# A gated graph network on eight cores: the first segment by passes, group 1's statistics in one block, one weight half added by its DMA

## The chip, the cores and the metric

The kernel runs on one Trainium2 chip, on 8 cores that each take an eighth of the batches and exchange nothing. The time is device microseconds (us) of the slowest core, and the figure of a kernel is the median of its runs.

## What is computed

```
h = max(layernorm(x), 0)                      # x: 32 batches of 256 x 256, layernorm over the last axis
repeat 3 times:
    a_in = a_out = adj @ h                    # per batch
    av = concat([a_in, a_out])
    z  = sigmoid(av @ W3.T + b3 + h @ U3.T + bu3)
    r  = sigmoid(av @ W4.T + b4 + h @ U3.T + bu3)
    hv = tanh(av @ W5.T + b5 + (r*h) @ U5.T + bu5)
    h  = (1-z)*h + z*hv
return x + h
```

W3, W4 and W5 are 256 x 512. Both halves of `av` are the same, so each of them acts as the sum of its two 256 x 256 halves.

## The kernel before, in words

A core has 4 batches, in two groups of two. A group is 512 rows (two batches of 256 rows) by 256 features. The kernel goes through 6 segments, group 0 and group 1 in turns, three steps each. In a segment TensorE works through: the aggregate `adj @ h` into `ps_a`, the product with U3 into `ps_r`, W4 on top of it (`r_product`, from which ScalarE makes r), W5 into `ps_h`, W3 minus W4 on top of `ps_r` (`z_product`, matrix W34), and U5 times r*h on top of `ps_h`. From segment 1 on, the aggregate of a segment is put inside the U3 product.

Every operand is split into a rounded part (`_hi`, written by ScalarE) and the rest (`_lo`, written by VectorE), and every product is three matmuls: hi by hi, hi by lo, lo by hi (`triple`, lines 313 to 315). A matmul has 128 x 128 weights and 512 moving columns, 256 in the first segment's aggregate and U3 product, which go batch by batch.

There is no scheduler: each engine has its own program, its order is the order of the code, and semaphores join them. What the prediction speaks of:

- **SyncE** (lines 240 to 251) issues all loads on one queue: x of group 0 in three parts, adj, U3, W4, W5, the biases, W3, x of group 1, U5, the bias rows.
- **VectorE** (from line 778) runs for group 0: statistics of batch 0 (`statistics` L656, `mean_variance` L662, `variance_eps` L667), normalising (`normalise_first` L681), `split_first` L687, the rest of adj (`split_matrix` L719), the turned state's rest (`split_turned` L701), then the same for batch 1, whose statistics stand behind `split_turned(0, 0)`. Then the sums of the halves of W4, W5 and W3 (`sum_halves` L707), their rests, the rest of the aggregate (`split_a` L724), `difference` L713, and, between them, the statistics of group 1. In segment 1 it makes the new state of group 0 (`make_delta` L742 to `make_blocks` L759) and splits group 1's aggregate, both in the order of the loop over segments.
- **ScalarE** rounds (`round_matrix` L511, `round_first` L516, `round_turned` L536, `round_a` L547) and does the sigmoids and tanhs. In the first segment it makes group 1's normalised x and rounds it in one instruction.
- **GpSimd** raises the variance to the power -0.5 (`inverse_root` L296), three times: batch 0, batch 1, group 1.
- **TensorE** turns a batch with four 128 x 128 transposes (`turn` L354), then `first_aggregate`, six matmuls of ones that nobody reads (`BRIDGE`, L439), `first_u3`, the same for batch 1 without the six, then W4, W5, W34 and U5 of segment 0, the turns of group 1, its aggregate, and segment 1.

Segment 0's waits on TensorE stand ahead of whole blocks: both parts of U3 and of the turned state ahead of `first_u3`, and both parts of W4 and of the aggregate ahead of `r_product`. In the segment loop, TensorE's W4 product of each half k waits for that half of the aggregate's rest:

```
for k in range(KC):
    pe.wait_ge(a_split, KC * s + k + 1)
    for o in range(KC):
        mm = product(ps_r, W4, o, a_hi, a_lo, k, False, k == KC - 1)
```

Of the kernel before, what the change touches and what calls it, by code (L numbers as in the profile page):

```python
# [13 lines left out]
P = 128  # L14
# [5 lines left out]
BRIDGE = 6  # L20
# [8 lines left out]
def gnn_kernel(nc, x, adj_t, weights, bias_cols_in, bias_rows_in, out):  # L29
# [21 lines left out]
    with ExitStack() as ctx:  # L51
# [15 lines left out]
        w_nat = {k: sb(f"{k}_nat", [P, 2 * KC, D]) for k in ("w3", "w4", "w5")}  # L67
# [60 lines left out]
        loaded = {k: sem(f"{k}_loaded") for k in ("adj", "u3", "w4", "w5", "w3", "u5", "bias")}  # L128
# [110 lines left out]
        def _(sp):  # L239
# [11 lines left out]
            sp.dma_start(bias_rows[:], bias_rows_in).then_inc(loaded["bias"], 16)  # L251
# [30 lines left out]
        def _(pool):  # L282
# [27 lines left out]
        def _(pe):  # L310
# [27 lines left out]
            def aggregate_group(s):  # L338

                pe.wait_ge(a_split, KC * s)  # L340
                for c in range(KC):
                    if s >= GROUPS:

                        pe.wait_ge(nat_split, KC * (s - GROUPS) + c + 1)
                    for b in range(GB):
                        mm = aggregate(s % GROUPS, c, b)
                    mm.then_inc(agg_done, 1)
# [10 lines left out]
            def first_aggregate(b):  # L358

                half = slice(b * N, (b + 1) * N)  # L360
                pe.wait_ge(mat_hi_ready, ADJ + 1)
                for m in range(NCH):
                    i = b * NCH + m

                    pe.wait_ge(first_split, i + 1)
                    for c in range(KC):
                        cols = slice(c * P, (c + 1) * P)

                        pe.matmul(ps_a[:, c, half], nat_hi[0][:, i, cols], mat_hi[:, ADJ, m, :],
                                  start=i == 0, stop=False, skip_group_check=True)  # L370
                        pe.matmul(ps_a[:, c, half], nat_lo[0][:, i, cols], mat_hi[:, ADJ, m, :],
                                  start=False, stop=False, skip_group_check=True)
                pe.wait_ge(mat_ready, ADJ + 1)
                for c in range(KC):
                    for m in range(NCH):
                        mm = pe.matmul(ps_a[:, c, half], nat_hi[0][:, b * NCH + m, c * P:(c + 1) * P],
                                       mat_lo[:, ADJ, m, :], start=False, stop=b == GB - 1 and m == NCH - 1,
                                       skip_group_check=True)
                    if b == GB - 1:
                        mm.then_inc(agg_done, 1)  # L380

            def first_u3(b):

                half = slice(b * N, (b + 1) * N)
                pe.wait_ge(hT_split, b + 1)
                for o in range(KC):
                    cols = slice(o * P, (o + 1) * P)
                    for k in range(KC):
                        triple(ps_r[:, o, half], mat_hi[:, U3, k, cols], mat_lo[:, U3, k, cols],
                               hT_hi[0][:, k, half], hT_lo[0][:, k, half], b == 0 and k == 0, False)  # L390
# [534 lines left out]
```

## Time and profile before

| | us |
|---|---|
| median of 3 runs | 122.32 (122.08 to 122.39) |
| the profiled execution | 121.99 |
| its span on the slowest core (core 5) | 120.4 |
| spans of the other cores | 120.1 to 120.3 |
| TensorE busy | 112.7 (94%) |
| VectorE busy | 82.2 (68%) |
| ScalarE busy | 60.8 (51%) |
| GpSimd busy | 7.4 (6%) |

The profile is of one execution. Its span runs from the first to the last instruction on a core; the execution's own time is 1.6 us more than the longest span. Times in the profile count from the span's start. TensorE's busy time is that of pipelined matmuls, of which the next starts before the last has ended, so that the distance of their starts is what a matmul costs.

### The profile page before, as it was taken

To read this page: it belongs to the slowest core of one execution; us is meant where nothing else is said; L and a number is where in the kernel's file an instruction comes from. 1 tells how busy PE (TensorE), PEld (TensorE's weight loads), DVE (VectorE), ACT (ScalarE), POOL (GpSimd) and SP (SyncE) were. 2 spreads that over 40 slices of the span, in tenths; PEclk is the share of its full clock that TensorE was granted. 3 is DMA by queue.
4 is the path that set the end of the run, shared out by engine and by line. 5 is a ranking of instruction groups with operands and counts; after the bars stand their busy time and mean duration, and the time that the engine had idled before them with its cause. 6 is when DMAs were issued, how large, how long until landed. Compare 5 with 4: busy or idle time off the path is not lost.

```text
span 120.4 us, 1950 instructions; the slowest of 8 cores (120.1 to 120.4 us)
## 1 busy us (share of the span) xinstructions
PE 112.7 (94%) x587; PEld 95.1 (79%) x587; DVE 82.2 (68%) x150; ACT 60.8 (51%) x100; POOL 7.4 (6%) x16
## 2 busy tenths in 40 slices
PE   4978989999999999999999999999999999999960
PEld 3756977888988888988888978888988889888960
DVE  0468799974999807988419698159787088846672
ACT  3152593599656547166373258272564561176050
POOL 4202000300000000000000000000000000000530
PEclk9999999999999999999999999999999999999997
DMA  2999900000004520025400107300225100255404
GB/s 68 156 276 311 315 10 8 0 3 0 0 0 178 124 52 0 0 87 141 113 7 5 63 29 180 79 0 0 87 101 143 25 0 0 90 144 118 170 21 163
DMA packets 9516, 9.83 MB, mean 82 GB/s; under 512 B 1185, under 2 KB 7073, under 8 KB 9506
## 3 DMA queue, kind: packets, MB, share of 16 engines
q1 hardware_dynamic: 9074, 9.45, 27.3%
q10 hardware_dynamic: 432, 0.26, 0.8%
q8 instruction: 5, 0.08, 0.3%
q14 instruction: 5, 0.04, 0.1%
HBM read 6.04 MB, written 3.67 MB: 81 GB/s over the span
## 4 chain that ended last, share of the span: by engine, by line
PE 82%; DVE 6%; issue 4%; DMA 2%; POOL 1%; ACT 1%; DVEq 1%; ACTq 0%; POOLq 0%
PE ps_r L313 14%; PE ps_r L315 14%; PE ps_r L314 14%; PE ps_h L314 9%; PE ps_h L315 9%; PE ps_h L313 9%; PE ps_a L313 4%; PE ps_a L314 4%; PE ps_a L315 4%; DMA x_in<-dram_x 2%; POOL rstd L296 1%; DVE stats L656 1%; DVE hT_lo L701 1%; DVE normed L681 1%; DVE nat_lo L687 1%
## 5 line engine op out<-in xcount | busy, mean ns | idle before, releaser
L313 PE MATMUL ps_r<-a_hi,mat_hi 128*128 128x512 f32 x48 | 19.1, 398 | 0.0
L315 PE MATMUL ps_r<-a_hi,mat_lo 128*128 128x512 f32 x48 | 19.0, 397 | 0.0
L314 PE MATMUL ps_r<-a_lo,mat_hi 128*128 128x512 f32 x48 | 19.0, 395 | 0.0
L775 DVE TENSOR_TENSOR nat_lo<-moved,nat_hi 128x512 fp32r<-128x512 f32 x8 | 5.2, 688 | 15.7 <-ACT nat_hi L589 15.7
L547 ACT ACTIVATE a_hi<-ps_a 128x512 fp32r<-128x512 f32 x12 | 7.1, 599 | 15.7 <-PE ps_a L315 15.6
L569 ACT ACTIVATE z<-ps_r,bias_z 128x512 f32<-128x512 f32 x12 | 8.2, 689 | 11.6 <-PE ps_r L315 11.6
L313 PE MATMUL ps_r<-hT_hi,mat_hi 128*128 128x512 f32 (+1 forms) x28 | 10.4, 373 | 1.1 <-DVE mat_lo L719 0.5
L313 PE MATMUL ps_a<-mat_hi,nat_hi 128*128 128x256 f32 x40 | 11.4, 284 | 0.0
L315 PE MATMUL ps_a<-mat_hi,nat_lo 128*128 128x256 f32 x40 | 11.3, 281 | 0.0
L314 PE MATMUL ps_a<-mat_lo,nat_hi 128*128 128x256 f32 x40 | 11.2, 281 | 0.0
L555 ACT ACTIVATE r<-ps_r,bias_r 128x512 f32<-128x512 f32 x12 | 8.2, 689 | 6.0 <-PE ps_r L315 6.0
L313 PEld LDWEIGHTS ps_r<-a_hi,mat_hi 128*128 128x128 f32 x48 | 9.0, 188 | 2.3 <-issue 0.3
L315 PEld LDWEIGHTS ps_r<-a_hi,mat_lo 128*128 128x128 f32 x48 | 9.0, 188 | 2.2
L314 PEld LDWEIGHTS ps_r<-a_lo,mat_hi 128*128 128x128 f32 x48 | 9.1, 189 | 2.1
L724 DVE TENSOR_TENSOR a_lo<-ps_a,a_hi 128x512 fp32r<-128x512 f32 x12 | 8.2, 689 | 3.3 <-ACT a_hi L547 3.3
L314 PE MATMUL ps_r<-hT_lo,mat_hi 128*128 128x512 f32 (+1 forms) x28 | 10.1, 362 | 0.0
L315 PE MATMUL ps_r<-hT_hi,mat_lo 128*128 128x512 f32 (+1 forms) x28 | 10.1, 362 | 0.0
L731 DVE TENSOR_TENSOR rh<-r,hT 128x512 f32<-128x512 f32 x12 | 8.1, 690 | 2.9 <-ACT r L555 2.8
L561 ACT ACTIVATE rh_hi<-rh 128x512 fp32r<-128x512 f32 x12 | 7.5, 634 | 2.6 <-DVE rh L731 2.3
L736 DVE TENSOR_TENSOR rh_lo<-rh,rh_hi 128x512 fp32r<-128x512 f32 x12 | 8.1, 690 | 0.8 <-ACT rh_hi L561 0.2
L306 POOL TENSOR_TENSOR kept<-x_in,zh_less_h 128x256 f32<-128x256 f32 x4 | 2.8, 735 | 88.4 <-DVE zh_less_h L863 88.4
L314 PE MATMUL ps_h<-a_lo,mat_hi 128*128 128x512 f32 x20 | 8.0, 398 | 0.0
(114 smaller groups left out, 247.6 us busy)
## 6 DMA issues: line engine op xcount, KB each, us to landing
bounce<-blocks SPq DMA_DIRECT2D x10, 256.0 KB, 2.0
moved<-bounce SPq DMA_DIRECT2D x38, 64.0 KB, 2.3
w_nat<-dram_w SPq DMA_DIRECT2D x3, 512.0 KB, 8.3
u_nat<-dram_u SPq DMA_DIRECT2D x2, 256.0 KB, 7.8
x_in<-dram_x SPq DMA_DIRECT2D x1, 512.0 KB, 9.2
dram_out<-y_out SPq DMA_DIRECT2D x1, 512.0 KB, 3.2
dram_out<-y_out SPq DMA_DIRECT2D x3, 128.0 KB, 2.0
x_in<-dram_x SPq DMA_DIRECT2D x2, 128.0 KB, 2.5
```

The lines of the kernel that those rows point to most:

```text
L306: nc.gpsimd.tensor_tensor(kept[:, i], x_in[1][:, i], zh_less_h[:, i], ALU.subtract).then_inc(kept_ready, 1)
L313: pe.matmul(dst, st_hi, mv_hi, start=first, stop=False, skip_group_check=True)
L314: pe.matmul(dst, st_hi, mv_lo, start=False, stop=False, skip_group_check=True)
L315: return pe.matmul(dst, st_lo, mv_hi, start=False, stop=last, skip_group_check=True)
L547: nc.scalar.activation(a_hi[:, c, :], ps_a[:, c, :], ACT.Copy).then_inc(a_hi_ready, 1)
L555: nc.scalar.activation(r[:, o, :], ps_r[:, o, :], ACT.Sigmoid, bias=bias_r[:, o:o + 1]).then_inc(r_ready, 1)
L561: nc.scalar.activation(rh_hi[:, c, :], rh[:, c, :], ACT.Copy).then_inc(rh_hi_ready, 1)
L569: nc.scalar.activation(z[:, o, :], ps_r[:, o, :], ACT.Sigmoid, bias=bias_z[:, o:o + 1]).then_inc(z_ready, 1)
L724: nc.vector.tensor_tensor(a_lo[:, c, :], ps_a[:, c, :], bits(a_hi[:, c, :]), ALU.subtract).then_inc(a_split, 1)
L731: nc.vector.tensor_tensor(rh[:, c, :], r[:, c, :], hT[q][:, c, :], ALU.mult).then_inc(rh_ready, 1)
L736: nc.vector.tensor_tensor(rh_lo[:, c, :], rh[:, c, :], bits(rh_hi[:, c, :]), ALU.subtract).then_inc(rh_split, 1)
L775: nc.vector.tensor_tensor(chunk(nat_lo[q], k), moved_chunk(q, k), chunk(bits(nat_hi[q][:]), k), ALU.subtract).then_inc(nat_split, 1)
```

## The change

- SyncE loads the first half of W3 straight into `w_sum["w3"]`, ahead of W5. GpSimd, behind its second power, waits for that load and issues a DMA that adds the second half onto it. VectorE no longer adds them.
- VectorE makes batch 1's statistics of group 0 ahead of `split_turned(0, 0)`. The four statistics of group 1, their mean and variance and the epsilon stand in a block behind the bias sums, ahead of `difference` and of the rest of W5, and the sum of W5 comes after `split_a`.
- TensorE goes through segment 0 pass by pass (all hi by hi first, then the two others), each pass with its own wait. The six matmuls of ones are gone.
- Group 1's first state is rounded and split batch by batch. ScalarE rounds its turned state ahead of the tanhs of segment 0, VectorE splits it ahead of `make_delta`, and the bias row's sum, which now has a semaphore of its own, stands behind that.

```diff
-BRIDGE = 6
@@ sync
             sp.dma_start(w_nat["w4"][:], weights["w4"]).then_inc(loaded["w4"], 16)
+            sp.dma_start(w_sum["w3"][:], weights["w3"][:, 0:KC]).then_inc(loaded["w3"], 16)
             sp.dma_start(w_nat["w5"][:], weights["w5"]).then_inc(loaded["w5"], 16)
-            sp.dma_start(bias_cols[:], bias_cols_in).then_inc(loaded["bias"], 16)
-            sp.dma_start(w_nat["w3"][:], weights["w3"]).then_inc(loaded["w3"], 16)
+            sp.dma_start(bias_cols[:], bias_cols_in).then_inc(loaded["cols"], 16)
@@ gpsimd
             for b in range(GB):
                 inverse_root(0, batch(b), b + 1)
+            pool.wait_ge(loaded["w3"], 16)
+            pool.dma_start(w_sum["w3"][:], weights["w3"][:, KC:2 * KC], accum_op=ALU.add).then_inc(w_summed["w3"], 16)
             inverse_root(1, slice(0, RB), GB + 1)
@@ tensor
+                def one_pass(nat, mat, first, stop):
+                    for c in range(KC):
+                        for m in range(NCH):
+                            mm = pe.matmul(ps_a[:, c, half], nat[0][:, b * NCH + m, c * P:(c + 1) * P],
+                                           mat[:, ADJ, m, :], start=first and b == 0 and m == 0,
+                                           stop=stop and m == NCH - 1, skip_group_check=True)
+                        if stop:
+                            mm.then_inc(agg_done, 1)
+
                 pe.wait_ge(mat_hi_ready, ADJ + 1)
+                pe.wait_ge(first_hi_ready, (b + 1) * NCH)
+                one_pass(nat_hi, mat_hi, True, False)
+                pe.wait_ge(first_split, (b + 1) * NCH)
+                one_pass(nat_lo, mat_hi, False, False)
+                pe.wait_ge(mat_ready, ADJ + 1)
+                one_pass(nat_hi, mat_lo, False, b == GB - 1)
...
+            def by_pass(dst, mat, mv_hi, mv_lo, hi_ready, lo_ready, first, done):
...
+                pe.wait_ge(mat_hi_ready, mat + 1)
+                for k in range(KC):
+                    for o in range(KC):
+                        hi_ready(o, k)
+                        one(o, k, mat_hi, mv_hi, first and k == 0, False)
+                pe.wait_ge(mat_ready, mat + 1)
+                for o in range(KC):
+                    for k in range(KC):
+                        one(o, k, mat_lo, mv_hi, False, False)
+                for o in range(KC):
+                    for k in range(KC):
+                        lo_ready(k)
+                        mm = one(o, k, mat_hi, mv_lo, False, not first and k == KC - 1)
+                    if done is not None:
+                        mm.then_inc(done, 1)
@@ scalar
             round_a(0)
+            copy_turned(0)
             round_matrix(W5, w_summed["w5"], 1)
-            copy_turned(0)
-            round_matrix(W34, w_diff_ready, 1)
             act.wait_ge(bias_ready, 3)
             make_r(0)
+            round_matrix(W34, w_diff_ready, 1)
             round_matrix(U5, loaded["u5"], 16)
             round_rh(0)
-            for i in range(RB):
-                normalise_second(i)
-            round_second()
+            for b in range(GB):
+                for i in range(RB)[batch(b)]:
+                    normalise_second(i)
+                round_second(b)
             make_z(0)
+            round_turned(1, range(GB))
             make_hv(0)
@@ vector
-            split_turned(0, 0)
             dve.wait_ge(x0_loaded[2], 16)
             statistics(0, batch(1))
             mean_variance(0, batch(1), 3)
             variance_eps(0, batch(1), 2)
+            split_turned(0, 0)
             split_matrix(U3)
```

`first_u3` is written in passes in the same way as `first_aggregate`; its first pass waits for the rounded parts alone.

On VectorE, from the rest of the aggregate to the rest of W5 (`mat_lo<-w5_sum`), before (`stats` and `mean_var1` are group 1's statistics):

```order
L724 TENSOR_TENSOR a_lo<-ps_a,a_hi 128x512 x2
L719 TENSOR_TENSOR mat_lo<-w5_sum,mat_hi 128x512
L707 TENSOR_TENSOR w3_sum<-w3_nat 128x512
L713 TENSOR_TENSOR w_diff<-w3_sum,w4_sum 128x512
L808 TENSOR_TENSOR bias_z<-bias_cols 128x2
...
L656 BN_STATS stats<-x_in1 128x6 x2
L719 TENSOR_TENSOR mat_lo<-w_diff,mat_hi 128x512
L656 BN_STATS stats<-x_in1 128x6 x2
```

And in the change:

```order
L750 TENSOR_TENSOR a_lo<-ps_a,a_hi 128x512 x2
L733 TENSOR_TENSOR w5_sum<-w5_nat 128x512
L831 TENSOR_TENSOR bias_z<-bias_cols 128x2
L832 TENSOR_TENSOR bias_r<-bias_cols 128x2
L833 TENSOR_TENSOR bias_h<-bias_cols 128x2
L682 BN_STATS stats<-x_in1 128x6 x4
L688 BN_AGGR mean_var1<-stats 128x2 x4
L693 TENSOR_SCALAR var_eps1<-mean_var1 128x4
L739 TENSOR_TENSOR w_diff<-w3_sum,w4_sum 128x512
L745 TENSOR_TENSOR mat_lo<-w5_sum,mat_hi 128x512
```

The rest of W5 came right behind the aggregate's rest; now ten small and three large instructions stand between them.

On VectorE in segment 1, from the turned state of group 1 (`hT_lo1`) to the second half of its aggregate's rest, before:

```order
L742 TENSOR_TENSOR delta<-hv,hT0 128x512
L748 TENSOR_TENSOR delta<-z,delta 128x512
L701 SCALAR_TENSOR_TENSOR hT_lo1<-ps_t,hT_hi1 128x2x256 x2
L742 TENSOR_TENSOR delta<-hv,hT0 128x512
L754 TENSOR_TENSOR hT0<-hT0,delta 128x512
L748 TENSOR_TENSOR delta<-z,delta 128x512
L724 TENSOR_TENSOR a_lo<-ps_a,a_hi 128x512
L759 STREAM_TRANSPOSE blocks<-hT0 128x4x4x32
L754 TENSOR_TENSOR hT0<-hT0,delta 128x512
L724 TENSOR_TENSOR a_lo<-ps_a,a_hi 128x512
```

And in the change:

```order
L727 SCALAR_TENSOR_TENSOR hT_lo1<-ps_t,hT_hi1 128x2x256 x2
L850 TENSOR_TENSOR bias_row<-bias_rows 1x256
L768 TENSOR_TENSOR delta<-hv,hT0 128x512
L774 TENSOR_TENSOR delta<-z,delta 128x512
L768 TENSOR_TENSOR delta<-hv,hT0 128x512
L780 TENSOR_TENSOR hT0<-hT0,delta 128x512
L774 TENSOR_TENSOR delta<-z,delta 128x512
L750 TENSOR_TENSOR a_lo<-ps_a,a_hi 128x512
L785 STREAM_TRANSPOSE blocks<-hT0 128x4x4x32
L780 TENSOR_TENSOR hT0<-hT0,delta 128x512
L750 TENSOR_TENSOR a_lo<-ps_a,a_hi 128x512
```

The turned state is ahead of the first delta now, and the bias row has come in between.

## Rows read from the trace of the kernel before

**Rows 1.** The page's slices: the granted TensorE clock, in tenths, forty slices.
```profile
PEclk9999999999999999999999999999999999999997
```

**Rows 2.** Busy time by stretch: us; PE, PEld, DVE, ACT, POOL busy; clock, DMA.
```profile
33.00:110.00 77.00, 77.00 (x380) 64.19 (x381) 53.51 (x82) 39.47 (x61) 0.00 (x0) 1.00 0.24 68
```

**Rows 3.** Timeline of TensorE, 11 to 36 us: start, duration, what, idle before.
```profile
11.98 0.35 PE L313 MATMUL ps_r<-hT_hi,mat_hi 128*128 128x256 f32 x1 [0.50 <-DVE mat_lo L719]
...
13.47 0.60 PE L354 MATMUL ps_t<-ident,normed 128*128 128x128 f32 x4
...
16.13 0.36 PE L313 MATMUL ps_r<-hT_hi,mat_hi 128*128 128x256 f32 x1 [0.48 <-DVE hT_lo L701]
...
17.64 0.39 PE L313 MATMUL ps_r<-a_hi,mat_hi 128*128 128x512 f32 x1
...
23.25 0.40 PE L313 MATMUL ps_r<-a_hi,mat_hi 128*128 128x512 f32 x1
...
28.88 1.03 PE L354 MATMUL ps_t<-ident,normed 128*128 128x128 f32 x8
...
35.76 0.39 PE L313 MATMUL ps_r<-a_hi,mat_hi 128*128 128x512 f32 x1
```

**Rows 4.** Timeline of VectorE, 9 to 23 us.
```profile
9.12 0.69 DVE L701 SCALAR_TENSOR_TENSOR hT_lo<-ps_t,hT_hi 128x512 fp32r<-128x512 f32 x1
9.72 0.74 DVE L656 BATCH_NORM_STATS2 stats<-x_in 128x6 f32<-128x256 f32 x2
...
11.03 0.69 DVE L719 TENSOR_TENSOR mat_lo<-u_nat,mat_hi 128x512 fp32r<-128x512 f32 x1
12.39 0.74 DVE L681 TENSOR_SCALAR normed<-x_in,mean_var,rstd 128x256 f32<-128x256 f32 x2 [0.67 <-POOL rstd L296]
13.42 0.76 DVE L687 SCALAR_TENSOR_TENSOR nat_lo<-normed,nat_hi 128x256 fp32r<-128x256 f32 x2 [0.29 <-ACT nat_hi L516]
14.10 1.29 DVE L707 TENSOR_TENSOR w_sum<-w_nat 128x512 f32<-128x512 f32 x2
...
15.30 0.69 DVE L701 SCALAR_TENSOR_TENSOR hT_lo<-ps_t,hT_hi 128x512 fp32r<-128x512 f32 x1
...
19.77 0.15 DVE L808 TENSOR_TENSOR bias_z<-bias_cols 128x2 f32<-128x2 f32 x1
...
19.98 0.75 DVE L656 BATCH_NORM_STATS2 stats<-x_in 128x6 f32<-128x256 f32 x2
20.68 0.69 DVE L719 TENSOR_TENSOR mat_lo<-w_diff,mat_hi 128x512 fp32r<-128x512 f32 x1
21.29 0.75 DVE L656 BATCH_NORM_STATS2 stats<-x_in 128x6 f32<-128x256 f32 x2
...
22.73 1.29 DVE L731 TENSOR_TENSOR rh<-r,hT 128x512 f32<-128x512 f32 x2
```

**Rows 5.** Timeline of VectorE, 25 to 37 us.
```profile
25.83 0.41 DVE L821 TENSOR_TENSOR bias_row<-bias_rows 1x256 f32<-1x256 f32 x1
...
29.92 0.69 DVE L742 TENSOR_TENSOR delta<-hv,hT 128x512 f32<-128x512 f32 x1 [0.51 <-ACT hv L575]
...
36.12 0.69 DVE L724 TENSOR_TENSOR a_lo<-ps_a,a_hi 128x512 fp32r<-128x512 f32 x1
```

**Rows 6.** Timeline of ScalarE, 14 to 15 us.
```profile
14.17 0.60 ACT L536 ACTIVATE hT_hi<-ps_t 128x512 fp32r<-128x512 f32 x1 [0.53 <-PE ps_t L354]
14.88 0.63 ACT L511 ACTIVATE mat_hi<-w_sum 128x512 fp32r<-128x512 f32 x1
```

**Rows 7.** Timeline of GpSimd, 5 to 13 us.
```profile
5.31 0.71 POOL L296 TENSOR_TENSOR rstd<-var_eps,neg_half 128x2 f32<-128x2 f32 x1 [2.83 <-DVE var_eps L667]
11.24 1.04 POOL L296 TENSOR_TENSOR rstd<-var_eps,neg_half 128x2 f32<-128x2 f32 x1 [5.23 <-DVE var_eps L667]
```

**Rows 8.** The page's DMA issues: count, KB each, median us from issue to landing.
```profile
w_nat<-dram_w SPq DMA_DIRECT2D x3, 512.0 KB, 8.3
...
x_in<-dram_x SPq DMA_DIRECT2D x1, 512.0 KB, 9.2
```

More of the change, by code:

```diff
@@ L127, in gnn_kernel @@
         x1_loaded = sem("x1_loaded")
-        loaded = {k: sem(f"{k}_loaded") for k in ("adj", "u3", "w4", "w5", "w3", "u5", "bias")}
+        loaded = {k: sem(f"{k}_loaded") for k in ("adj", "u3", "w4", "w5", "w3", "u5", "cols", "rows")}
         ident_zero = sem("ident_zero")
@@ L360, in first_aggregate @@
                 half = slice(b * N, (b + 1) * N)
-                pe.wait_ge(mat_hi_ready, ADJ + 1)
[L362 to L372, printed above, removed]
@@ new lines, in first_u3, with one @@
+                pe.wait_ge(hT_hi_ready, b + 1)
+                pe.wait_ge(mat_hi_ready, U3 + 1)
+                one_pass(mat_hi, hT_hi, True)
+                pe.wait_ge(hT_split, b + 1)
+                one_pass(mat_hi, hT_lo, False)
+                pe.wait_ge(mat_ready, U3 + 1)
+                one_pass(mat_lo, hT_hi, False)
+            def by_pass(dst, mat, mv_hi, mv_lo, hi_ready, lo_ready, first, done):
+                def one(o, k, st, mv, start, stop):
+                    return pe.matmul(dst[:, o, :], st[:, mat, k, o * P:(o + 1) * P], mv[:, k, :],
+                                     start=start, stop=stop, skip_group_check=True)
+                pe.wait_ge(mat_hi_ready, mat + 1)
[4 more added lines that the diff above has]
+                pe.wait_ge(mat_ready, mat + 1)
@@ L523, in normalise_second, with round_second @@
                                      scale=rstd[1][:, i:i + 1]).then_inc(normed_ready[1][i // NCH], 1)
[L525 to L529 removed]
+            def round_second(b):
+                act.wait_ge(normed_ready[1][b], NCH)
+                nc.scalar.activation(nat_hi[1][:, batch(b)], normed[1][:, batch(b)],
+                                     ACT.Relu).then_inc(second_hi_ready, 1)
             def round_turned(q, batches):
@@ L802, in _ @@
             split_a(0, 1)
-            split_matrix(W5)
-            sum_halves("w3")
-            difference()
-            dve.wait_ge(loaded["bias"], 16 * 2)
+            sum_halves("w5")
+            dve.wait_ge(loaded["cols"], 16)
             nc.vector.tensor_tensor(bias_z[:], bias_cols[:, B_W3], bias_cols[:, B_U3], ALU.add).then_inc(bias_ready, 1)
@@ L811, in _ @@
             dve.wait_ge(x1_loaded, 16)
-            statistics(1, batch(0))
+            statistics(1, slice(0, RB))
+            mean_variance(1, slice(0, RB), 4)
+            variance_eps(1, slice(0, RB), 3)
+            difference()
+            split_matrix(W5)
+            make_rh(0)
+            negate_mean()
             split_matrix(W34)
-            statistics(1, batch(1))
-            mean_variance(1, slice(0, RB), 5)
-            variance_eps(1, slice(0, RB), 3)
-            make_rh(0)
             split_matrix(U5)
-            negate_mean()
             split_rh(0)
+            for b in range(GB):
+                split_second(b)
+            for b in range(GB):
+                split_turned(1, b)
+            dve.wait_ge(loaded["rows"], 16)
             nc.vector.tensor_tensor(bias_row[:], bias_rows[:, 0], bias_rows[:, 1], ALU.add).then_inc(bias_row_ready, 1)
-            split_second()
             for s in range(1, SEGS):
@@ L827, in _ @@
                 make_zdelta(s - 1, 0)
-                if s == 1:
-                    for b in range(GB):
-                        split_turned(1, b)
                 make_delta(s - 1, 1)
```

55 lines of the change are left out of this document (19 added, 36 removed).

## The prediction

> **What bounds it now.** I looked first at busy time by stretch. From 33 to 110 us TensorE is busy in 77.00 of 77.00 us, at a granted clock of 1.00 [rows 2]. Nothing that the other engines do there costs time, and what shifts TensorE at 33 us should shift the end by as much. The change can gain or lose only ahead of that, so I read the timelines up to 38 us. The reader is to see three things in them.
>
> First, TensorE stands idle 0.50 us ahead of batch 0's U3 product and 0.48 us ahead of batch 1's [rows 3]. Second, from 17.64 us, the start of W4, to the turns at 28.88 it runs without a gap: the last 24 matmuls take 28.88 - 23.25 = 5.63 us, 0.235 each [rows 3]. VectorE has work in most of that time but isn't waited for. Third, the waits come from a line of steps: GpSimd's second power, 11.24 to 12.28 [rows 7], then batch 1 normalised at 12.39, its rest at 13.42 [rows 4], its products.
>
> Segment 1 is tight as well. VectorE starts group 0's new state at 29.92 and reaches the second half of the aggregate's rest at 36.12, done 36.81 [rows 5]. TensorE needs it for the second half of W4, six matmuls behind 35.76 [rows 3], at 37.17. With a hand-over of 0.14 to 0.26 us (next part) 0.1 to 0.2 us are to spare.
>
> **The head: 0.60 us earlier.** Batch 1's statistics stand ahead of the turned state's rest, and VectorE's large instructions start 0.60 apart (9.12, 9.72) [rows 4]. Statistics start at 9.12, the power at 10.64, and with the same 1.04 us the normalising starts at 11.79 for 12.39. The last instruction before it, U3's rest, still starts at 11.03; it leaves VectorE free at 11.63, so a faster power gains 0.16 us at most.
>
> TensorE: batch 1's rest starts 1.03 us behind the normalising and takes 0.76 [rows 4], done 13.58, plus a hand-over. The hand-over to TensorE is 0.26 us at 11.98 (the rest of U3 ended at 11.03 + 0.69 = 11.72) [rows 3, 4], and 0.14 at 16.13 (the turned state's rest ended at 15.30 + 0.69 = 15.99) [rows 3, 4]; I take 0.14 here and 0.20 later. Then come 8 matmuls of the aggregate and 12 of U3. Twelve took 17.64 - 16.13 = 1.51 with their start, so 0.12 each: 2.40 us. W4 starts at 16.12, **1.5 us earlier**. Passes let the hi part run while the rest is made; that is why U3 has no gap of its own then. The six matmuls of ones filled a wait and cost nothing; without them TensorE has more idle stretches under 0.6 us. The clock stays at its full level in every slice but the last [rows 1], over idle of 0.5 us too; I price their loss at nothing, with 0.5 us (one us at half the rate) as the other end.
>
> **Where it is given back: W5.** In the change the rest of W5 stands behind the statistics block, and TensorE's second pass of W5 waits for it. VectorE, from the normalising at X = 11.79: W4's sum starts at X + 1.71 (14.10 - 12.39) [rows 4], 13.50; done 14.19; ScalarE rounds it in 0.63, with 0.10 at each hand-over, as from the turns' end at 13.47 + 0.60 to 14.17 [rows 3, 6], so that W4's rest starts at 15.02. Four large steps of 0.60 (W4's rest, two of the aggregate, W5's sum): 17.42. Three bias sums, 19.98 - 19.77 = 0.21: 17.63. Statistics, two in 20.68 - 19.98 = 0.70: 18.33. The last two with mean, variance and epsilon, 22.73 - 21.29 = 1.44: 19.77. The difference, 0.60: 20.37. W5's rest, 0.69: 21.06. Handed over, 21.26 [all rows 4].
>
> TensorE is there at 16.12 + 16 x 0.235 = 19.88. **It waits 1.4 us**, and the lead is gone. Eight matmuls and 0.06 for the restart: 23.20 at the end of W5, for 23.25 before. W34 and U5 keep their 5.63 us: their rests follow on VectorE at about 22.2 and 22.8, ahead of TensorE's 24.1 and 26.9. The turns start at T = 28.83 for 28.88: **0.05 us earlier**.
>
> Taking W3's sum from VectorE is in this sum (0.60 us less between W4 and the block). Its load is off the chain if it lands by 19.77; of that a rival.
>
> **Where it is lost: segment 1.** Now group 1's turned state comes first. Turn to ScalarE is 14.17 - 13.47 = 0.70 [rows 3, 6]; rounding, 0.60 [rows 6], and 0.10 bring VectorE's first split to T + 1.40. Two splits, 1.20. The bias row: a single row takes 0.41 [rows 5], the next may start 0.33 behind it. The first delta starts at T + 2.93; before it was T + 1.04 [rows 3, 5], with the splits inside. From there to the second half of the aggregate's rest were 6.20 us [rows 5], 1.20 of them the splits, so 5.00: it starts at T + 7.93, ends at T + 8.62 and is handed over at T + 8.82 = 37.65.
>
> TensorE would be ready for that half by 37.1, the 37.17 of before less 0.05, or sooner, since its start of the segment no longer waits for the turned state. It waits, restarts in 0.06, and does six matmuls in 1.41: 39.12. Before, W4 of segment 1 ended at 35.76 + 12 x 0.235 = 38.58. **0.5 us later**, and by [rows 2] so is the end.
>
> **Sum.** -1.5 (head), +1.4 (wait for W5's rest), +0.6 (bias row and turned state ahead of the new state, less the 0.1 spare): +0.5 us. The profiled execution took 121.99; 122.5 by this sum. It lies 0.3 under the median of 122.32, so I forecast **122.8 us**, 0.4% slower. The measurement can tell about 0.3%, 0.37 us, from no change: faster is below 121.95, slower above 122.69.
>
> Bounds: the power may gain 0.16 or lose 0.60 (first rival), each hand-over is 0.07 either way, the bias row between 0.1 (the next may overlap it) and 0.45. The sum runs from +0.1 to +1.2.
>
> **The rivals.**
>
> *The power doesn't come earlier.* The second power took 1.04 us where the first took 0.71 [rows 7]; beside the second ran U3's rest, two inputs in SBUF, from 11.03. That rest keeps its place, so if it is what held the power, the power still ends near 12.28, and all that is behind it comes 0.60 later than summed: 123.4 us. For it speaks the equal code; against it that the power now starts 0.4 us ahead of the rest. The Trainium skill ("SBUF — State Buffer", Who interferes with whom) says that a VectorE instruction with two SBUF inputs and a GpSimd one that reads SBUF exclude each other for the whole instruction, whichever starts first. By that rule the power would now be first, end at 11.35 and push U3's rest to there, so that normalising starts at 11.95 and the kernel takes 123.0. The trace agrees in part: 12.28 is later than 11.24 + 0.71, but earlier than a start at the rest's end would give.
>
> *The added half lands late.* No DMA that adds, and none from GpSimd, is in the trace. It can go out at about 11.7, behind the power. A load of 512 KB takes 8.3 to 9.2 us from issue to landing on the full queue [rows 8]; from 11.7 that is 20.9, 1.1 us past the 19.77 at which the difference wants it, and W5's rest stands behind that: 123.9 us. The lower end is no cost. I take no cost: those 8.3 to 9.2 us were spent behind the other loads of one queue, which this one leaves behind it, and it has eight us. The Trainium skill ("DMA: Bandwidth & Descriptors", Anatomy of one DMA — SWDGE (gpsimd) path) gives 2.0 us plus bytes over 436 GB/s, an estimate of 2.6 us here and a landing near 14.5; no row of this trace shows such a DMA.
>
> *Segment 1 does not wait.* If the splits and the bias row overlap more than the rows say, or VectorE catches up 0.5 us, TensorE has only its lead at the turns and the wait for the turned state taken away: 122.0 to 122.3, no change.
>
> *Faster: the lead survives W5.* It decides whether VectorE ends W5's rest by 19.7 rather than 21.06. Then TensorE turns at 27.4, and even with the loss in segment 1 the end is 0.85 us earlier, 121.5 us. It would need 1.3 us less between 15.02 and 21.06, where every step has a row; only if the statistics block ran beside something instead of behind it. Halfway there it is no change.
>
> **Chances.** The forecast's own case 0.48, of which 0.38 slower and 0.10 within 0.3% (its range 122.4 to 123.1); power not earlier 0.12, late half 0.08, both slower; segment 1 does not wait 0.20, same; lead survives 0.12, faster. Slower 0.58, same 0.30, faster 0.12. The range: leaving out the lower half of the faster case and the upper part of the late one gives 121.8 to 123.6 us.
>
> **What would show it.** Right: VectorE's second normalising near 11.8; TensorE's W4 near 16.1; one idle stretch of about 1.4 us on TensorE near 20 us, released by W5's rest (`mat_lo`); the turns within 0.2 us of 28.8; idle of 0.3 to 0.5 us in segment 1's W4, released by `a_lo`; nothing idle from 40 to 110 us. Wrong: W5 without a wait, `w_diff` waiting for a DMA, a normalising at 12.4, or the granted clock below 1.00 between 8 and 22 us.

## The result and the profile after

The changed kernel takes 122.92 us (median of 6 runs, 122.47 to 123.33), the kernel before 122.32 beside it (6 runs, 121.87 to 122.69): a ratio of 1.005, 95% interval 1.0026 to 1.0075. Forecast were 122.8 us and slower. The profiled execution took 122.47 us with a span of 120.6 on its slowest core, core 3; before it was 121.99 and 120.4, on core 5. (A median is over all runs; a ratio leaves out an execution that lay more than 1.5% above the fastest of its kernel.)

TensorE's timeline after, core 3, against [rows 3]:

```profile
8.18 0.71 PE L368 MATMUL ps_a<-mat_hi,nat_hi 128*128 128x256 f32 x4 [0.57 <-ACT nat_hi L542]
...
11.27 0.72 PE L389 MATMUL ps_r<-hT_lo,mat_hi 128*128 128x256 f32 x4 [0.73 <-DVE hT_lo L727]
11.87 0.72 PE L389 MATMUL ps_r<-hT_hi,mat_lo 128*128 128x256 f32 x4
12.43 0.60 PE L357 MATMUL ps_t<-ident,normed 128*128 128x128 f32 x4
...
16.02 1.09 PE L405 MATMUL ps_r<-a_hi,mat_hi 128*128 128x512 f32 x4
...
21.07 1.18 PE L405 MATMUL ps_h<-a_hi,mat_lo 128*128 128x512 f32 x4 [1.16 <-DVE mat_lo L745]
...
28.64 1.03 PE L357 MATMUL ps_t<-ident,normed 128*128 128x128 f32 x8
...
35.59 0.47 PE L314 MATMUL ps_r<-a_hi,mat_hi 128*128 128x512 f32 x1 [0.24 <-DVE a_lo L750]
...
37.39 0.47 PE L314 MATMUL ps_r<-a_hi,mat_hi 128*128 128x512 f32 x1 [0.15 <-DVE a_lo L750]
...
38.87 0.39 PE L314 MATMUL ps_h<-a_hi,mat_hi 128*128 128x512 f32 x1
```

W4 starts at 16.02 for 17.64, a lead of 1.6 us. W5's second pass waits 1.16 us for VectorE, and the turns start at 28.64 for 28.88: 0.24 of the lead is left. In segment 1 both halves of `a_lo` come late, and W5 of segment 1 starts at 38.87. Before, twelve matmuls from 35.76 on, it started at 38.56. So 0.31 us of loss are left on TensorE, and from 40 to 110 us it is busy in 70.00 of 70.00 us at a granted clock of 1.00: nothing is won or lost there.

VectorE's timeline after, same core, against [rows 4, 5]:

```profile
9.12 0.74 DVE L682 BATCH_NORM_STATS2 stats<-x_in 128x6 f32<-128x256 f32 x2
...
11.04 0.68 DVE L745 TENSOR_TENSOR mat_lo<-u_nat,mat_hi 128x512 fp32r<-128x512 f32 x1
11.64 0.73 DVE L707 TENSOR_SCALAR normed<-x_in,mean_var,rstd 128x256 f32<-128x256 f32 x2
...
14.85 0.69 DVE L745 TENSOR_TENSOR mat_lo<-w_sum,mat_hi 128x512 fp32r<-128x512 f32 x1 [0.23 <-ACT mat_hi L537]
...
17.47 1.40 DVE L682 BATCH_NORM_STATS2 stats<-x_in 128x6 f32<-128x256 f32 x4
...
19.63 0.69 DVE L739 TENSOR_TENSOR w_diff<-w_sum 128x512 f32<-128x512 f32 x1
20.24 0.69 DVE L745 TENSOR_TENSOR mat_lo<-w_sum,mat_hi 128x512 fp32r<-128x512 f32 x1
...
30.04 1.29 DVE L727 SCALAR_TENSOR_TENSOR hT_lo<-ps_t,hT_hi 128x512 fp32r<-128x512 f32 x2 [2.97 <-ACT hT_hi L562]
31.24 0.40 DVE L850 TENSOR_TENSOR bias_row<-bias_rows 1x256 f32<-1x256 f32 x1
31.57 0.67 DVE L768 TENSOR_TENSOR delta<-hv,hT 128x512 f32<-128x512 f32 x1
...
36.56 0.68 DVE L750 TENSOR_TENSOR a_lo<-ps_a,a_hi 128x512 fp32r<-128x512 f32 x1
```

The two slowest cores can be laid side by side, as on both VectorE ends the adjacency's rest and begins the next step at 9.12. Four statistics and what follows them (17.47 to 20.24) stand ahead of W5's rest. (From the aggregate's rest to W5's rest it is two large instructions, W5's sum and the difference, and twelve short ones, not three and ten.) The turned state's rest and the bias row stand from 30.04 to 31.57 ahead of group 0's new state, whose second `a_lo` starts at 36.56 for 36.12.

GpSimd's timeline after, against [rows 7], and then the DMA issues of that core, against [rows 8]:

```profile
10.64 0.70 POOL L295 TENSOR_TENSOR rstd<-var_eps,neg_half 128x2 f32<-128x2 f32 x1 [4.43 <-DVE var_eps L693]
11.64 1.04 POOL L301 DMA_DIRECT2D w_sum<-dram_w  x1 [0.30 <-issue]
```

```profile
w_sum<-dram_w SPq DMA_DIRECT2D x1, 256.0 KB, 7.2
w_sum<-dram_w POOLq DMA_DIRECT2D x1, 256.0 KB, 6.5
```

The power took 0.70 us for 1.04. The adding half landed 6.5 us from the start of its issue, at 18.1, and `w_diff` at 19.63 did not wait for it. On the other seven cores GpSimd first waited for W3's first half to land, and issued as late as 13.65 (core 5). The least room was on core 2: issued at 12.78, landed 5.2 us later at 18.0, wanted at 19.10.

**Where the 0.6 us are.** A result lists the span of each core, so its time can be taken apart into the median core's span (the mean of the fourth and fifth of the eight), the slowest core's distance from it, and what lies outside the spans. These are means over the executions in which no core's mean clock was under 0.988, called below "without a fallen clock"; "before" is the kernel before in the three groups of runs that stood beside the experiments (56 of 62 executions).

| | median core | slowest above it | outside the span |
|---|---|---|---|
| before | 120.25 | 0.53 | 1.63 |
| after | 120.50 | 0.57 | 1.84 |
| after, once more (below) | 120.58 | 0.48 | 1.86 |

Over both groups of the change the schedule accounts for 0.29 us and 0.22 lie outside the spans; the distance between cores did not grow. That is 0.5 us in all, within the 0.3 to 0.9 us that the interval of the ratio gives.

### The profile page after: what moved, and what is told of

Its sections match the earlier page's. It is cut to its first block, busy times and chain, and to the rows that moved or that the text cites. A ratio compares the mean times of both kernels' runs of the same rounds, so it can differ in the third digit from the quotient of the medians.

```text
span 120.6 us, 1968 instructions; the slowest of 8 cores (120.1 to 120.6 us)
## 1 busy us (share of the span) xinstructions
PE 112.0 (93%) x581; PEld 93.8 (78%) x581; DVE 81.6 (68%) x150; ACT 60.8 (50%) x101; POOL 8.2 (7%) x17
## 4 chain that ended last, share of the span: by engine, by line
PE 77%; DVE 9%; issue 5%; DMA 2%; ACT 2%; DVEq 1%; POOL 1%; SPq 0%; ACTq 0%; POOLq 0%
PE ps_r L314 11%; PE ps_r L315 11%; PE ps_r L316 10%; PE ps_h L316 7%; PE ps_h L315 7%; PE ps_h L314 7%; PE ps_r L405 4%; PE ps_h L405 4%; PE ps_a L315 4%; PE ps_a L316 4%; PE ps_a L314 4%; PE ps_r L389 2%; DMA x_in<-dram_x 2%; PE ps_a L368 1%; DVE hT_lo L727 1%
## 5 line engine op out<-in xcount | busy, mean ns | idle before, releaser
L314 PE MATMUL ps_r<-a_hi,mat_hi 128*128 128x512 f32 x40 | 16.0, 400 | 0.4 <-DVE a_lo L750 0.4
L315 PE MATMUL ps_r<-a_lo,mat_hi 128*128 128x512 f32 x40 | 15.9, 397 | 0.0
L316 PE MATMUL ps_r<-a_hi,mat_lo 128*128 128x512 f32 x40 | 15.8, 395 | 0.0
L314 PEld LDWEIGHTS ps_r<-a_hi,mat_hi 128*128 128x128 f32 x40 | 7.5, 188 | 2.9 <-issue 1.2
L316 PEld LDWEIGHTS ps_r<-a_hi,mat_lo 128*128 128x128 f32 x40 | 7.5, 188 | 1.9
L315 PEld LDWEIGHTS ps_r<-a_lo,mat_hi 128*128 128x128 f32 x40 | 7.5, 188 | 1.7
L315 PE MATMUL ps_r<-hT_lo,mat_hi 128*128 128x512 f32 x20 | 8.0, 398 | 0.0
L314 PE MATMUL ps_r<-hT_hi,mat_hi 128*128 128x512 f32 x20 | 7.9, 395 | 0.0
L316 PE MATMUL ps_r<-hT_hi,mat_lo 128*128 128x512 f32 x20 | 7.9, 394 | 0.0
L601 ACT ACTIVATE hv<-ps_h,bias_h 128x512 f32<-128x512 f32 x10 | 6.7, 687 | 2.0 <-PE ps_h L316 2.0
```

The source lines that it names most:

```text
L314: pe.matmul(dst, st_hi, mv_hi, start=first, stop=False, skip_group_check=True)
L315: pe.matmul(dst, st_hi, mv_lo, start=False, stop=False, skip_group_check=True)
L316: return pe.matmul(dst, st_lo, mv_hi, start=False, stop=last, skip_group_check=True)
L601: nc.scalar.activation(hv[:, o, :], ps_h[:, o, :], ACT.Tanh, bias=bias_h[:, o:o + 1]).then_inc(hv_ready, 1)
```

## The experiments

Each is an edit of the changed kernel unless it says otherwise. "Before" ran on the same chip, 122.25 to 122.47 us by group.

**1. W5's rest two statistics earlier.**

```diff
-            statistics(1, slice(0, RB))
-            mean_variance(1, slice(0, RB), 4)
+            statistics(1, batch(0))
+            split_matrix(W5)
+            statistics(1, batch(1))
+            mean_variance(1, slice(0, RB), 5)
...
-            split_matrix(W5)
```

> The changed kernel, with the rest of W5 behind the first two of group 1's four statistics. My theory: TensorE's wait of 1.16 us ahead of W5's second pass (21.07 us in the changed kernel's trace) is VectorE's order alone. W5's rest then starts near 18.2 us and the wait is under 0.1 us. Everything on TensorE from there comes about 1.1 us earlier less a wait of up to 0.3 us that may open ahead of W34's second pass; turns near 27.6 to 27.8 instead of 28.64. Segment 1's waits stay. Time: 0.8 to 1.1 us under the changed kernel, 0.3 to 0.6 us under the kernel before (ratio 0.995 to 0.998). Rival, the wait is only moved (W34's rest comes as much too late as W5's did): turns at 28.4 to 28.7, time that of the changed kernel, ratio 1.004 to 1.005.

122.11 us, ratio 0.997 (0.9952 to 0.9988). TensorE's timeline, core 2:

```profile
18.56 1.10 PE L405 MATMUL ps_h<-a_hi,mat_hi 128*128 128x512 f32 x4
19.50 1.10 PE L405 MATMUL ps_h<-a_hi,mat_lo 128*128 128x512 f32 x4
20.44 1.09 PE L405 MATMUL ps_h<-a_lo,mat_hi 128*128 128x512 f32 x4
21.69 1.17 PE L405 MATMUL ps_r<-a_hi,mat_hi 128*128 128x512 f32 x4 [0.16 <-issue]
```

W5's passes follow each other at 0.94 us, so the wait is gone; W34 starts 0.3 us late instead. The median core is at 119.64: 0.86 to 0.94 of the 1.16 us reach the end. This is the forecast's faster rival brought about, with W5's rest in time; it was priced at 121.5 us, 0.6 less than it measured.

**2. The bias row first.** Its sum stands ahead of the two `split_second`.

```diff
+            dve.wait_ge(loaded["rows"], 16)
+            nc.vector.tensor_tensor(bias_row[:], bias_rows[:, 0], bias_rows[:, 1], ALU.add).then_inc(bias_row_ready, 1)
             for b in range(GB):
                 split_second(b)
             for b in range(GB):
                 split_turned(1, b)
-            dve.wait_ge(loaded["rows"], 16)
-            nc.vector.tensor_tensor(bias_row[:], ...
```

> The changed kernel, with the bias row's sum ahead of the splits of group 1's first state, in time that VectorE has idle. My theory: VectorE's first delta comes 0.33 us earlier, and TensorE's waits of 0.24 and 0.15 us ahead of the two halves of segment 1's W4 shrink to under 0.1 us in sum, with their restarts. Time: 0.3 to 0.45 us under the changed kernel (ratio to the kernel before about 1.001 to 1.003). Rival, the waits come from the turned state and ScalarE's order rather than from the bias row: the waits stay, no change from the changed kernel (ratio 1.005).

123.73 us, ratio 1.0102 (1.0065 to 1.014). In the profile the turns of core 2 start at 28.74 and the second half of `a_lo` is used at 37.16:

```profile
35.37 0.47 PE L314 MATMUL ps_r<-a_hi,mat_hi 128*128 128x512 f32 x1
...
37.16 0.47 PE L314 MATMUL ps_r<-a_hi,mat_hi 128*128 128x512 f32 x1 [0.15 <-DVE a_lo L750]
```

From turns to W5 of segment 1 it is 9.89 us for 10.23: the 0.33 us of the bias row are won, and in the two executions without a fallen clock the median core is at 120.08 for 120.50. But in the 4 others one single core had a mean clock of 0.979 to 0.986 and took 121.8 to 123.1 us. The schedule got better and the time worse.

**3. The adding DMA undone.** VectorE sums W3's halves right ahead of the difference; W3 is loaded whole, behind the bias columns.

```diff
-            pool.wait_ge(loaded["w3"], 16)
-            pool.dma_start(w_sum["w3"][:], weights["w3"][:, KC:2 * KC], accum_op=ALU.add)...
...
+            sum_halves("w3")
             difference()
             split_matrix(W5)
```

> The changed kernel with the adding DMA undone: W3 loaded whole behind W5, VectorE sums it just ahead of the difference. My theory: VectorE's line to W5's rest grows by 0.6 to 0.7 us, all of it on TensorE's wait: idle ahead of W5's second pass 1.7 to 1.9 us, turns at 29.2 to 29.4; time 0.6 to 0.7 us over the changed kernel (ratio to before 1.009 to 1.012). Rival, the DMA from GpSimd costs something of its own (queue, start, end of the program) that the traces do not show as a wait: then taking it away wins that back and the time is at or under the changed kernel's.

124.74 us, ratio 1.0192 (1.0169 to 1.0215). TensorE's timeline, core 4:

```profile
21.20 1.99 PE L403 MATMUL ps_h<-a_hi,mat_lo 128*128 128x512 f32 x4 [1.97 <-DVE mat_lo L743]
22.98 1.87 PE L403 MATMUL ps_h<-a_lo,mat_hi 128*128 128x512 f32 x4
24.68 1.10 PE L403 MATMUL ps_r<-a_hi,mat_hi 128*128 128x512 f32 x4
```

The same core by stretches of 2 us (length, TensorE busy and its instructions, granted clock, DMA share, GB/s):

```profile
20.00:22.00 2.00, 0.80 (x2) 0.82 0.00 0
22.00:24.00 2.00, 2.00 (x6) 0.50 0.00 0
24.00:26.00 2.00, 2.00 (x9) 0.83 0.01 4
```

The wait grew by 0.8 us, but the time by 1.8. Behind the wait the granted clock of cores 1, 4 and 5 fell to 0.50, the 1.2 GHz level, and on core 4 four matmuls took 1.78 us for 0.94. On core 4 the turns start at 30.31, on core 2, whose clock stayed at 1.00, at 28.76. In all four executions 2 to 4 cores had a mean clock of 0.977 to 0.983. So the adding DMA spares the changed kernel 0.8 us of schedule, and about one us more by the clock.

**4. Batch 1's statistics back behind the turned state's rest.**

```diff
             split_matrix(ADJ)
+            split_turned(0, 0)
             dve.wait_ge(x0_loaded[2], 16)
...
-            split_turned(0, 0)
```

> The changed kernel with batch 1's statistics of group 0 back behind the rest of batch 0's turned state. My theory: the head line (statistics, power, normalising) sets everything to the turns through VectorE's order, so normalising comes 0.6 us or more later (12.2 to 12.4 where the changed kernel has 11.64; the power is then beside U3's rest again and takes 1.04 us for 0.70), and so do W5's rest and the turns; time 0.6 to 0.8 us over the changed kernel (ratio 1.009 to 1.012). Rival, the wait at W5 hides the head: its length falls by what comes late and the time stays (ratio 1.005).

124.26 us, ratio 1.0133 (1.0097 to 1.017); on executions without a fallen clock the median core is at 121.25, 0.75 us above the change. TensorE waits 0.84 us for the rest of U3 and 0.37 for batch 1's state, core 2:

```profile
11.31 0.71 PE L389 MATMUL ps_r<-hT_hi,mat_lo 128*128 128x256 f32 x4 [0.84 <-DVE mat_lo L745]
12.39 0.73 PE L357 MATMUL ps_t<-ident,normed 128*128 128x128 f32 x4 [0.37 <-DVE normed L707]
```

On the median core the move is worth what the head's arithmetic said; the median run lies 1.3 us above the change, more than the 0.6 to 0.8 expected, since two of the six executions had fallen clocks and the slowest core lay further from the median one. W5's wait stays 1.15 there: what is late in the head shifts VectorE too. In this profile cores 1 and 5 stood at 0.50 for some microseconds of the head.

The power is back beside U3's rest, as expected. Core 2 and core 0, GpSimd's row and then VectorE's of each:

```profile
10.68 1.04 POOL L295 TENSOR_TENSOR rstd<-var_eps,neg_half 128x2 f32<-128x2 f32 x1 [4.67 <-DVE var_eps L693]
10.47 0.69 DVE L745 TENSOR_TENSOR mat_lo<-u_nat,mat_hi 128x512 fp32r<-128x512 f32 x1
```

```profile
11.22 1.16 POOL L295 TENSOR_TENSOR rstd<-var_eps,neg_half 128x2 f32<-128x2 f32 x1 [4.67 <-DVE var_eps L693]
11.13 0.69 DVE L745 TENSOR_TENSOR mat_lo<-u_nat,mat_hi 128x512 fp32r<-128x512 f32 x1
```

On seven cores the power starts 0.20 or 0.21 us behind the rest and takes 1.04, on core 0 it starts 0.09 behind and takes 1.16. Its end is 1.24 to 1.25 us behind the rest's start on all eight.

By now a second theory was open: the changed kernel's waits let the clock fall, and part of its loss is that. Four runs tested it.

**5. The changed kernel once more**, unchanged.

> The changed kernel itself, once more, as the measure for the other runs of this group. Both theories: 122.8 to 123.0 us, 0.3 to 0.7 us above the kernel before, all granted clocks at 1.00 in most of its executions. Clock theory (TensorE's granted clock falls on single cores after the waits that the change left in the first 21 us, and the slowest core sets the time): its executions spread over more than 1 us, and the slow ones show one core at a mean clock under 0.99.

122.97 us, ratio 1.0059 (1.0044 to 1.0073), all six within 0.5 us, and no core under 0.99. In the change's 12 executions, the first six and these, no clock fell.

**6. Four matmuls of ones in W5's wait.**

```diff
+                if mat == W5:
+                    ones_into(ps_a[:, 0, :], 4)
                 pe.wait_ge(mat_ready, mat + 1)
```

> Four matmuls of ones (some 0.86 us at 0.216 us each) into the unused sum of a before the second pass of W5, inside the wait of 1.16 us. Theory of the schedule: they change nothing, 122.9 us. Clock theory: the wait at W5's second pass is what lets the clock fall on single cores; with it filled, the mean clock of every core stays at 1.00, the spread between executions shrinks and the median falls by 0.2 to 0.5 us, to 122.4 to 122.7. If instead they reach past the wait on cores whose wait is short, the time rises by up to 0.3 us.

123.18 us, ratio 1.0072 (1.005 to 1.0094). The wait shrank to 0.22 to 0.25 us over the cores and nothing was gained: the clock theory is wrong for the change. The profile shows what does spread the cores. Core 3 has a span of 122.1 where the others have 120.1 to 120.7. ScalarE's timeline on it:

```profile
8.14 0.63 ACT L543 ACTIVATE mat_hi<-adj_nat 128x512 fp32r<-128x512 f32 x1 [4.79 <-DMA adj_nat<-dram_adj_t]
```

In the profile of the change the slowest core has this at 6.80. The load of the adjacency lands 1.3 us later, and the core ends 1.5 us later (122.1 for 120.6).

**7. Experiment 3 with seven matmuls of ones in its wait.**

> The adding DMA undone (VectorE sums W3's halves), with seven matmuls of ones (1.5 us) in the wait of 1.97 us that this leaves at W5's second pass. Without them this kernel took 124.74 us and three cores of its profile fell to a granted clock of 0.50 for some 2 us right behind that wait. Clock theory: with the wait filled the clock stays at 1.00 on every core, and the time falls to 123.2 to 123.6 us (the change's own and 0.8 us more of waiting, less than a tenth of it hidden). Rival (the clock falls for another reason, and the 1.9 per cent were the late sum of W3): no difference, 124.5 to 124.9.

124.23 us, ratio 1.017 (1.0126 to 1.0215). Three executions have no fallen core: 123.68 to 123.88. In two others one core was at 0.981 and 0.986, and in one, at 134.11 us, four were under 0.97. In the profile no clock falls behind W5 on any core. Core 4's had fallen in the head, behind another wait:

```profile
8.63 0.98 PE L355 MATMUL ps_t<-ident,normed 128*128 128x128 f32 x4 [2.00 <-DVE normed L711]
```

The ones do for experiment 3 what they did not do for the change: its second loss was the clock. They lie 0.1 to 0.3 us above the expectation, 0.1 of it outside the spans (1.98 to 2.01 us in these three for 1.85).

**8. Experiments 1 and 2 together.**

> W5's rest split two statistics earlier and the bias row summed before the second half of the normalised state is split, together. Schedule theory: W5's wait goes (1.1 us, of which 0.8 were kept in the measured time) and segment 1's first half of a_lo stops being late (0.3 us): 121.6 to 121.9 us, clearly below the change and 0.3 to 0.8 us below the kernel before. Clock theory: with no wait at W5 the clock does not fall either, so the loss that the bias row alone showed (123.73) does not come back. Rival (summing the bias row early itself costs, by its wait for a late DMA on VectorE): 122.5 to 123.0.

122.30 us, ratio 0.9974 (0.9938 to 1.001). Six of twelve executions have no fallen core, at 121.22 to 121.93 us (median core 119.24). In five others one core, in one several, had a mean clock of 0.986 or less. The schedule theory gives the first six; that the falls would go with W5's wait was wrong.

**9. The same with two matmuls of ones in the head's wait**, ahead of the pass with the turned state's rest.

> W5's rest early and the bias row early together, and two matmuls of ones (0.43 us) in the wait of 0.73 us ahead of the third pass that uses the rest of the turned state in the head. Without them the median core was at 119.2 us, but in 6 of 12 executions one core fell to a mean clock of 0.978 to 0.986 and took 2 us more. Clock theory with the head as its place: no core falls in more than one execution of ten, all executions near 121.4 us. Rival (the clock falls elsewhere, or for no reason in the schedule): falls remain in a third to a half of the executions, 121.4 us without and 123 us with one.

121.81 us, ratio 0.9967 (0.9937 to 0.9996). The median core is at 119.29, so they cost less than 0.1 us, and in 11 executions no mean clock fell under 0.988. In the profile core 7 waited for a load:

```profile
11.57 0.72 PE L389 MATMUL ps_r<-hT_hi,mat_hi 128*128 128x256 f32 x4 [2.14 <-ACT mat_hi L541]
```

It lost 1.4 us by that, its clock staying at 1.00. None of 11 against 6 of 12 speaks for the head as the place of the falls. Against it: experiments 1, 5, 6 and 12 have the same head without ones, and their clock fell in 1 of 35 executions.

**10. Group 0's last four products by outputs, as before.**

```diff
-            by_pass(ps_r, W4, a_hi, a_lo, ...
-            by_pass(ps_h, W5, a_hi, a_lo, ...
+            pe.wait_ge(mat_ready, W4 + 1)
+            r_product(0)
+            pe.wait_ge(mat_ready, W5 + 1)
+            hv_products(0, W5)
...
```

> The change with group 0's last four products (W4, W5, W34, U5) back in the order of before, by outputs, the head's passes kept. Schedule theory: W5 can then start only with the rest of W5 at 21.06 or so, while in the change its first pass of 0.94 us ran before: a wait of 2.1 us for 1.16, 0.9 us in all, 123.8 to 124.0 us. Clock theory on top: a wait that long is like the one of the run with W3 summed on VectorE, whose clock fell on 2 to 4 cores in every execution for 1.5 us: 124.8 to 125.5 us, with two or more cores at a mean clock of 0.977 to 0.983.

123.85 us, ratio 1.0138 (1.0103 to 1.0173): the schedule's number, with the median core 0.9 us above the change. TensorE, core 1:

```profile
20.54 0.47 PE L314 MATMUL ps_h<-a_hi,mat_hi 128*128 128x512 f32 x1 [1.74 <-DVE mat_lo L747]
```

The wait was 1.73 to 1.75 us and not 2.1, as W4, which now waits for both its parts and the whole aggregate, started some 0.3 us late ahead of it (core 1, 15.76). No core's clock fell behind it. Core 5's fell in the head, behind an idle stretch of 2.16 us (TensorE's timeline, then its stretches):

```profile
9.83 0.99 PE L368 MATMUL ps_a<-mat_hi,nat_hi 128*128 128x256 f32 x4 [2.16 <-ACT nat_hi L544]
```

```profile
10.00:12.00 2.00, 2.00 (x11) 0.52 0.83 272
12.00:14.00 2.00, 2.00 (x13) 0.63 0.64 248
```

**11. The kernel before with the adding DMA alone.** VectorE's sum of W3 is gone, all else is as before.

```diff
-            sp.dma_start(w_nat["w3"][:], weights["w3"]).then_inc(loaded["w3"], 16)
+            sp.dma_start(w_sum["w3"][:], weights["w3"][:, 0:KC]).then_inc(loaded["w3"], 16)
...
+            pool.wait_ge(loaded["w3"], 16)
+            pool.dma_start(w_sum["w3"][:], weights["w3"][:, KC:2 * KC], accum_op=ALU.add)...
...
-            sum_halves("w3")
```

> The kernel before with the adding DMA alone: first half of W3 loaded ahead of W5, second half added by GpSimd's DMA between the powers, VectorE's sum of W3 gone, all else as before. Theory: VectorE is not what TensorE waits for there in the kernel before, so nothing is gained and nothing lost: spans as before (120.2 to 120.3 us on the median core), 122.2 to 122.4 us. Rival (the adding DMA is what raised the time outside the span from 1.64 to 1.85 us in the change): 122.4 to 122.6 us with unchanged spans. Rival (the slow landing delays the difference, W34 and what follows): over 122.8 us.

121.96 us, ratio 0.9953 (0.9925 to 0.9981). No theory had this gain. TensorE where segment 1's U3 product begins, first in the kernel before and then here (both core 5):

```profile
32.51 0.28 PE L315 MATMUL ps_a<-mat_hi,nat_lo 128*128 128x256 f32 x1
32.87 0.47 PE L313 MATMUL ps_r<-hT_hi,mat_hi 128*128 128x512 f32 x1
33.17 0.39 PE L314 MATMUL ps_r<-hT_lo,mat_hi 128*128 128x512 f32 x1
```

```profile
32.41 0.28 PE L317 MATMUL ps_a<-mat_hi,nat_lo 128*128 128x256 f32 x1
32.52 0.40 PE L315 MATMUL ps_r<-hT_hi,mat_hi 128*128 128x512 f32 x1
...
38.15 0.40 PE L315 MATMUL ps_h<-a_hi,mat_hi 128*128 128x512 f32 x1
```

Before, 0.36 and 0.30 us pass where the step is 0.12 and 0.235 us: TensorE waited for the turned state's rest, though no idle time is printed, since it is too short. With the sum gone VectorE is earlier: its first delta of segment 1 starts at 28.95 for 29.92. From turns (28.78) to W5 of segment 1 it is 9.37 us for 9.68. The time outside the span stays at 1.64, so the adding DMA is not what raised it.

**12. W5's rest early, and group 1's preparations where they stood before.** Experiment 1, the bias row ahead of `split_second`, and:

```diff
             make_z(0)
-            round_turned(1, range(GB))
             make_hv(0)
+            round_turned(1, range(GB))
...
                 make_zdelta(s - 1, 0)
+                if s == 1:
+                    for b in range(GB):
+                        split_turned(1, b)
                 make_delta(s - 1, 1)
```

> W5's rest early, and the work of group 1 between the groups in the order of before (ScalarE: group 0's candidate ahead of the turned state of group 1; VectorE: bias row, then the rest of the normalised state, the rest of the turned state behind the first update). Schedule theory: the turns start as in the run with W5 early alone, and from the turns to W5 of segment 1 it is 9.68 us as before for 10.23: 0.5 us below that run, 119.1 us on the median core, 121.2 to 121.5 us. Rival (the order of before only had its 9.68 us because its turned state came later relative to TensorE): 9.9 us or more, 121.6 us.

121.17 us, ratio 0.9898 (0.987 to 0.9925): the best kernel here, 1.0% below before and 1.4% below the change, with the median core at 118.69, 0.4 us below the expectation. TensorE on core 4 turns at 27.15 and starts W5 of segment 1 at 36.55, 9.40 us later, which is what it takes when VectorE is in time (9.37 in experiment 11). VectorE begins the new state at 28.39 on core 5:

```profile
28.39 0.69 DVE L768 TENSOR_TENSOR delta<-hv,hT 128x512 f32<-128x512 f32 x1 [1.04 <-ACT hv L601]
```

## Why the prediction came out as it did

**The head: right.** Normalising at 11.64 (11.79 forecast), W4 at 16.02 (16.12). The power moved and took 0.70 us, so the first rival is out. It had 1.04 us on all 8 cores before, where U3's rest began some 0.21 us ahead of it, 0.70 on all 8 after, where the rest began 0.40 us behind it, and 1.04 to 1.16 in experiment 4, which put the rest ahead again. So the rest of U3 did hold the power, and it was the new order that freed it. The rest took 0.68 or 0.69 in every case. The Trainium skill ("SBUF — State Buffer", Who interferes with whom) lets either engine shut the other out. The case before fits it roughly (the power held behind the rest, though it ended at 12.28, 0.14 us sooner than a start at the rest's end, 11.72, would give); after, the two overlap from 11.04 to 11.34 and neither is longer, which does not.

**W5: the mechanism right, its end 0.2 us off.** The 1.4 us forecast and the 1.16 in the trace are not the same measure: the trace counts idle time from the end of a pass's last matmul, the forecast from where the next pass would have started. By starts the wait was 21.07 - 18.82 - 0.94 = 1.31 us, for 1.38. What was off is when W5's rest came: TensorE went on at 21.07 for 21.26. The power gained 0.15 us, nearly the 0.16 that the text gave as its most, and the last hand-over took 0.14 us for the 0.20 that I had taken. The turns came 0.24 us earlier for 0.05. Experiments 1 and 10 show the wait from both sides, and experiment 1 is what the faster rival would have needed.

**The adding DMA: off the chain as priced, worth more than priced.** Landing was 4.5 to 6.5 us from issue over the cores, for the 8.3 to 9.2 of the loads that the second rival went by. By the Trainium skill ("DMA: Bandwidth & Descriptors", Anatomy of one DMA — SWDGE (gpsimd) path) it was an estimate of 2.6; the rows show up to 2.5 times that. No core's difference waited, so the second rival is out, with 1.1 us to spare on the core with the least; the issue came up to 2 us later than the 11.7 that I had. But experiment 11 shows that VectorE's sum cost the kernel before 0.3 us, at segment 1's first product.

**Segment 1: the loss right, its place half right.** From turns to W5 it went from 9.68 to 10.23 us, 0.55 against 0.59 forecast. I had read 0.1 to 0.2 us of room at the second half of `a_lo`. That was so, but one product earlier the kernel before was already waiting. The change took that 0.3 away and put 0.87 at W4's two halves (0.63, 0.32, 0.55 and 0.31 us between matmuls where 0.235 is the step), for 0.55 net. The first delta came at 31.57, T + 2.93 as forecast. Segment 1 did wait, so the third rival is out. Experiments 2 and 12 give the loss back: the bias row alone 0.34, with the turned state behind the first update 0.83.

**The six matmuls of ones: right at nothing, for this schedule.** No clock fell in 12 executions, and experiment 6 gained nothing. (The kernel before, which has them, had a core under 0.988 in 6 of 62.) It is a near thing: with 0.8 us more of waiting (experiment 3) it falls each time.

**The sum: right in the total partly by luck.** Forecast was +0.5 on the profiled execution, measured 121.99 to 122.47. But two errors nearly cancel. On TensorE the loss was 0.31 us for the 0.54 of the working (W5 of segment 1 at 38.87 for 39.12), most of it W5's rest that came sooner, and the spans gave 0.3. And 0.2 us lie outside the span, where I had assumed no change. In the means that is 1.62 to 1.64 before, 1.84 to 1.86 in nearly all kernels with the change's schedule, 1.97 to 2.01 with W3 summed on VectorE, 1.76 with the old order of products, and 1.64 with the adding DMA alone. So it goes with the kernel and not with that DMA; what in the kernels sets it stays open.

**Still open.** Why the clock fell in 10 of 18 executions of experiments 2 and 8, and in none of the change's 12, is not shown: none of the profiled executions of those two had a fall. A late load is a candidate that no run tests: the two longest waits in the head behind which a clock fell (2.16 and 2.70 us) stand on cores where the adjacency came late (last section).

## What to carry over

A lead won in the head counts only up to the next place where the helping engine is in time: 1.6 us came to 0.24, and moving one 0.6 us instruction past two statistics gave 0.9 back. Look at the starts of single matmuls against their usual step, not only at printed idle times: 0.3 us of waiting was hidden in two of them, and the edit that took it away gained 0.5% (0.2 to 0.75). Where the slowest of eight cores sets the time, a better schedule is seen in the median core first, and a fallen clock on one core can eat it.

## What the runs showed of the hardware

TensorE's granted clock fell to 0.50 on single cores behind idle stretches of 1.94 to 1.97 us (all 8 cores of experiment 3 had one, 3 fell), 2.00, 2.16 and 2.70 us (one core each), for some 3 to 7 us at a time; four matmuls of 512 columns then took 1.7 to 1.8 us for 0.94. It fell on none of the 8 cores with 1.73 to 1.75 us, nor on those with 2.06 and 2.14. One core's fell in experiment 4 behind waits of 0.86 and 0.36 only, while the core beside it had the same two and kept its clock.

The adjacency's load lands at different times on the cores: ScalarE started on it between 5.10 and 7.62 us on all cores of the 14 profiles but three, and at 8.14, 8.44 and 9.09 us on those. The core with 8.14 ended 1.4 to 2.0 us behind the other seven, with no fall of its clock. The other two waited longest in the head, 2.16 and 2.70 us, and their clocks fell.

GpSimd was busy 1.03 to 1.04 us with issuing an adding DMA, and its third power, on four numbers a row, took 1.35 us before and 1.43 to 1.44 after, for the 0.70 of two. A power on two numbers that started 0.09 to 0.21 us behind a VectorE instruction with two inputs in SBUF ended 1.24 to 1.25 us behind that one's start; one that started 0.40 ahead of it took 0.70.
